# Where values are weighed, maxima computed and sums inverted between the score steps of a 16-head attention

### Which function is being tuned?

```python
scale = 1.0 / jnp.sqrt(D_K)                      # D_K = 64, 16 heads
q = jnp.einsum('bsd,hdk->bhsk', x, w_q)
k = jnp.einsum('bsd,hdk->bhsk', x, w_k)
v = jnp.einsum('bsd,hdk->bhsk', x, w_v)
scores = jnp.einsum('bhqk,bhmk->bhqm', q, k) * scale
weights = jax.nn.softmax(scores, axis=-1)
z = jnp.einsum('bhqm,bhmk->bhqk', weights, v)
z = jnp.transpose(z, (0, 2, 1, 3)).reshape(b, s, h * dk)
z = jnp.einsum('bse,ed->bsd', z, w_o)
...
x = _layernorm(x + (x + z))
...
```

### What does the change do?

`maxima_at` gives two maxima products to each even step from 4 to 12 and to step 13, and one to the other odd steps of 5 to 11. Values are weighed after every odd step, for the steps g-3 and g-2, instead of four steps at once after every fourth. The projections of the next pair lie before and after the scores of steps 0 and 2, in banks 7, 0, 1, 4 instead of 0, 1, 4, 5; the first of them waits until bank 7 is free of the sums. The sums of the previous pair are spread in steps 2 and 6 instead of 4 and 12, and inverted in steps 3 and 14 instead of 8 and 13. ScalarE and VectorE follow that order; ScalarE empties bank 6 after step 1 or 9 instead of 3 or 11.

```diff
--- before.py
+++ after.py
@@ -281,14 +281,16 @@
         ROW = [slice(64, 65), slice(0, 1)]
         N_G = 128
         VW = [QS[1][0], QS[1][1], KH[1][0], KH[1][1]]
-        U_B = (0, 1, 4, 5)
+        U_B = (7, 0, 1, 4)
         F_B = (7, 6, 3, 2)
         V_B = (2, 3, 6, 7)
 
         def maxima_at(t):
 
-            counts = [0, 0, 0, 1, 3, 1, 1, 1, 3, 1, 1, 1, 2, 1, 0, 0]
-            return range(sum(counts[:t]), sum(counts[:t + 1]))
+            first = [0]
+            for x in range(4, 14):
+                first.append(first[-1] + 1 + (x % 2 == 0 or x == 13))
+            return range(first[t - 4], first[t - 3]) if 4 <= t < 14 else range(0)
 
         def pe_l0(e):
             def turned(b):
@@ -409,10 +411,11 @@
                         e.wait_ge(s["a_zero"], 12)
                         if b:
                             e.wait_ge(s["a_yd"], 8)
-                    if nxt and t == 0:
+                    if nxt and t in (0, 2):
+                        if t == 0 and n > n0:
+                            e.wait_ge(s["a_nz"], 2 * (n - 1))
                         e.wait_ge(s["a_mhd"], n + 1)
-                        for u in range(2):
-                            proj(n + 1, u, U_B[u])
+                        proj(n + 1, t, U_B[t])
                     ks, ms = slice(k * 128, (k + 1) * 128), list(maxima_at(t)) if nxt else []
                     for half in range(2):
                         if x:
@@ -422,22 +425,23 @@
                         if t == 0:
                             e.wait_ge(s[f"row{n % 2}"], 32 * (n // 2 + 1))
                         mm(e, PS[:, 2 + half, :], KL[n % 2][a][:, ks], QM[n % 2][a][:, cs], False, True).then_inc(s["a_s"], 1)
-                        if nxt and half == 0 and t in (1, 2):
-                            proj(n + 1, t + 1, U_B[t + 1])
                         if len(ms) > half:
                             natural(n + 1, ms[half])
                     if nxt and t == 14:
                         rows_turned(n + 1)
-                    if x and t % 4 == 0:
-                        for f in range(g - 4, g):
-                            weigh(f)
-                    if x >= 16 and t in (4, 12):
-                        e.wait_ge(s["a_nz"], 2 * (n - 1) + t // 12)
-                        totals(n - 1, t // 12, 7)
-                    for m in ms[2:]:
-                        natural(n + 1, m)
-                for f in range(N_G * (b + 1) - 4, N_G * (b + 1) - 2):
-                    weigh(f)
+                    if x % 2 and x >= 3:
+                        weigh(g - 3)
+                        weigh(g - 2)
+                    if nxt and t in (0, 2):
+                        proj(n + 1, t + 1, U_B[t + 1])
+                    if x >= 16 and t in (2, 6):
+                        if t == 6:
+                            e.wait_ge(s["a_nz"], 2 * (n - 1) + 1)
+                        elif nxt:
+                            e.wait_ge(s["a_low"], 4 * (n + 1) + 1)
+                        else:
+                            e.wait_ge(s["a_nz"], 2 * (n - 1))
+                        totals(n - 1, t // 6, 7)
                 weigh(N_G * (b + 1) - 2)
                 weigh(N_G * (b + 1) - 1)
                 if b == 0:
@@ -510,22 +514,20 @@
                         f = g - N_P
                         e.wait_ge(s["a_pv"], f + 1)
                         e.wait_ge(s["a_add"], 7 * (f // 8) + max(f % 8, 1))
-                    nxt = n + 1 < n0 + 8
-                    if nxt and t == 0:
-                        for u in range(2):
-                            proj(n + 1, u, U_B[u])
                     for half in range(2):
                         e.wait_ge(s["a_s"], 2 * g + half + 1)
                         e.activation(a_P[:, g % N_P, half * 512:half * 512 + 512], PS[:, 2 + half, :],
                                      ACT.Exp).then_inc(s["a_exp"], 1)
-                        if nxt and half == 0 and t in (1, 2):
+                    if x % 8 == 1 and x > 8:
+                        emptied(g // 8 - 1)
+                    if n + 1 < n0 + 8:
+                        if t in (0, 2):
+                            proj(n + 1, t, U_B[t])
                             proj(n + 1, t + 1, U_B[t + 1])
-                    if x % 8 == 3 and x > 8:
-                        emptied(g // 8 - 1)
-                    if nxt and t in (8, 12):
-                        query(n + 1, t // 12)
-                    if nxt and t == 14:
-                        max_rows(n + 1)
+                        if t in (6, 8):
+                            query(n + 1, t // 8)
+                        if t == 14:
+                            max_rows(n + 1)
                 emptied(16 * b + 15)
                 if b == 0:
                     turned(1)
@@ -606,17 +608,17 @@
                 for x in range(N_G):
                     n, t = n0 + x // 16, x % 16
                     nxt = n + 1 < n0 + 8
-                    for u in ((0, 1), (2,), (3,))[t] if nxt and t < 3 else ():
-                        low(n + 1, u, U_B[u])
-                    ms = list(maxima_at(t)) if nxt else []
-                    for m in ms[:2]:
-                        maximum(n + 1, m)
-                    if x >= 16 and t in (8, 13):
-                        quotient = inverse(n - 1, t // 13, 7)
-                    if x >= 16 and t in (8, 9, 13, 14):
-                        pump([quotient], 2 if t in (8, 13) else 1)
-                    for m in ms[2:]:
-                        maximum(n + 1, m)
+                    if nxt and t in (1, 3):
+                        for u in (t - 1, t):
+                            low(n + 1, u, U_B[u])
+                    if nxt:
+                        for m in maxima_at(t):
+                            maximum(n + 1, m)
+                    if x >= 16:
+                        if t in (3, 14):
+                            quotient = inverse(n - 1, t // 14, 7)
+                        if t in (3, 4, 14, 15):
+                            pump([quotient], 2 if t in (3, 15) else 1)
                     pump(slow, 1)
                 if b == 0:
                     turned(1)
```

### Where does the old version spend its time?

How to read it: one execution, slowest core, us unless ns; L and a number is a source line. 1 busy time by engine, 2 the same in 40 slices (tenths; PEclk the granted TensorE clock), 3 DMA queues, 4 the chain that set the end, 5 groups by cost and what they waited for, 6 DMA issues and landing times.

```text
span 2642.5 us, 35259 instructions
## 1 busy us (share of the span) xinstructions
PE 2399.9 (91%) x13520; PEld 1707.8 (65%) x13520; DVE 1683.8 (64%) x3023; ACT 1255.5 (48%) x1967; POOL 895.9 (34%) x474
## 2 busy tenths in 40 slices
PE   8999998999999879899999999999799999995762
PEld 7555545745554559789898888898456666554521
DVE  5666755378675344877534433435788888879968
ACT  4565554255565224344444444444266656562442
POOL 3777775176776450200302210301230000303323
PEclk9999999999999989899999999999899999998885
DMA  2000001000000030000101101000333433310000
GB/s 78 13 19 19 13 13 44 13 13 13 25 13 9 17 120 1 33 1 1 64 1 33 33 5 37 9 1 1 90 88 89 93 86 85 83 34 14 1 1 32
DMA packets 57431, 88.08 MB, mean 33 GB/s; under 512 B 13992, under 2 KB 37808, under 8 KB 57264
## 3 DMA queue, kind: packets, MB, share of 16 engines
q1 hardware_dynamic: 56992, 85.70, 12.3%
q10 hardware_dynamic: 272, 0.13, 0.0%
HBM read 37.16 MB, written 2.10 MB: 15 GB/s over the span
## 4 chain that ended last, share of the span: by engine, by line
PE 75%; DVE 15%; ACT 4%; issue 3%; POOL 1%; DMA 1%; SPq 0%; ACTq 0%; DVEq 0%; POOLq 0%
PE PS L85 74%; DVE m_gl L1095 2%; DVE s_nm L1551 2%; ACT a_P L519 2%; ACT a_QS L469 1%; DVE X L271 1%; DVE st_s L232 1%; DVE x_E L1989 1%; DVE x_rd L1974 1%; POOL f_H L2182 1%; DVE a_nm L566 1%; DVE x_sm L1994 1%; DVE st_r L258 0%; DVE a_QS L552 0%; DVE st_r L262 0%
## 5 line engine op out<-in xcount | busy, mean ns | idle before, releaser
L1095 DVE TENSOR_TENSOR m_gl<-m_g,m_gh 128x512 fp32r<-128x512 f32 x288 | 257.9, 901 | 384.1 <-ACT m_g L934 384.1
L674 POOL TENSOR_TENSOR a_sum<-a_sum,a_P 128x1024 f32<-128x1024 f32 x192 | 455.9, 2374 | 81.5 <-ACT a_P L519 58.7
L519 ACT ACTIVATE a_P<-PS 128x512 f32<-128x512 f32 x512 | 295.4, 597 | 300.3 <-PE PS L85 292.5
L931 ACT ACTIVATE m_gh<-PS,cols 128x512 fp32r<-128x512 f32 x288 | 198.4, 689 | 467.6 <-PE PS L85 467.6
L566 DVE TENSOR_REDUCE a_nm<-PS 128x1 f32<-128x1024 f32 x256 | 302.2, 1215 | 133.0 <-PE PS L85 131.6
L1551 DVE TENSOR_REDUCE s_nm<-PS 128x1 f32<-128x512 f32 x512 | 330.9, 682 | 76.0 <-PE PS L85 73.5
L85 PE MATMUL PS<-m_w2h,m_gh 128*128 128x256 f32 x1152 | 323.7, 281 | 18.9 <-DVE m_gl L1095 18.7
L85 PE MATMUL PS<-m_w2l,m_gh 128*128 128x256 f32 x1152 | 322.2, 280 | 0.0
L85 PE MATMUL PS<-m_w2h,m_gl 128*128 128x256 f32 x1152 | 322.1, 280 | 0.0
L1449 ACT ACTIVATE s_P<-PS 128x1024 f32<-128x1024 f32 x256 | 248.1, 1022 | 106.6 <-PE PS L85 106.2
L85 PE MATMUL PS<-a_QS,a_KH 128*128 128x512 f32 x512 | 224.7, 439 | 17.9 <-ACT a_P L519 16.0
(11 more groups left out here) (286 smaller groups left out, 4187.6 us busy)
## 6 DMA issues: line engine op xcount, KB each, us to landing
m_raw<-in_m_w SPq DMA_DIRECT2D x16, 1024.0 KB, 5.1
s_Q<-s_T SPq DMA_DIRECT2D x128, 128.0 KB, 2.4
s_K<-s_T SPq DMA_DIRECT2D x128, 128.0 KB, 2.4
a_KH<-a_KH SPq DMA_DIRECT2D x64, 128.0 KB, 2.3
a_wr<-in_w_qk SPq DMA_DIRECT2D x16, 256.0 KB, 2.8
X<-in_x SPq DMA_DIRECT2D x4, 512.0 KB, 6.0
a_P<-in_w_v SPq DMA_DIRECT2D x8, 256.0 KB, 5.6
a_P<-in_w_o SPq DMA_DIRECT2D x2, 1024.0 KB, 5.8
```

Source lines behind the costliest of these rows:

```text
L519: e.activation(a_P[:, g % N_P, half * 512:half * 512 + 512], PS[:, 2 + half, :], ACT.Exp).then_inc(s["a_exp"], 1)
L674: e.tensor_tensor(o[:, :], a_P[:, (g - 1) % N_P, :] if k == 1 else o[:, :], a_P[:, g % N_P, :], ALU.add).then_inc(s["a_add"], 1)
L931: e.activation(m_gh[r][:, :], PS[:, 4 + n % 3, :], func, bias=cols[:, bcol:bcol + 1]).then_inc(s["m_gh"], 1)
L1095: e.tensor_tensor(m_gl[r][:, :], m_g0[r][:, :], m_gh[r][:, :].bitcast(F32), ALU.subtract).then_inc(s["m_gl"], 1)
```

### What were the times without the change?

| | before |
|---|---|
| median of three executions | 2649.84 us (2644.34 to 2651.84) |
| profiled execution, its own time | 2644.34 us |
| its span | 2642.5 us |
| TensorE matmul busy | 2399.9 us, 91% |
| VectorE busy | 1683.8 us, 64% |
| ScalarE busy | 1255.5 us, 48% |
| GpSimd busy | 895.9 us, 34% |
| L674, GpSimd sums of exponentials | 455.9 us, 2374 ns each |
| L519, ScalarE exponentials | 295.4 us, 597 ns each |
| L566, VectorE row maxima | 302.2 us, 1215 ns each |

### What did the forecast say?

TensorE, running matmuls in program order and nearly always occupied, was taken to bound the first attention stage. Waits less gains gave +13 us, first and last pairs -7, net +6: 2656 us, range 2632 to 2673.

### Did it help?

Change in run time: +0.59%.

The changed kernel takes 2664.17 us (median of five executions, 2662.79 to 2666.21), the kernel before 2649.84. The ratio is 1.0059, with a 95% interval of 1.0037 to 1.0083: slower by 0.6%, about 14 us. The profiled execution took 2660.77 us with a span of 2658.9.

What follows compares the result with a forecast made beforehand.

Steps and rivals of the forecast that it cites:

- Point 1: First attention stage: TensorE's program order sets the time; of 47.32 us a pair at most 3.5 us are idle.
- Point 2: Weighing two steps at a time hides exponentials nearly everywhere; about 2.2 us of 3.5 idle stay, 1.3 us a pair gained.
- Point 3: Step 3: VectorE's two reciprocals precede the first maximum, so TensorE's step 5 product waits about 2.4 us, in 12 pairs.
- Point 4: The sum: 12 x (2.4 - 1.3) = +13 us, less 7 us from first and last pairs, net +6 us.
- Point 5: Each batch's first pair, without totals, gains 1.3 us, its last, without projections, about 2: together -7 us.
- The other side: Low parts end a step earlier, the step 5 wait nearly vanishes, 22 us gained: 2628 us; faster given 0.25.

Runs made afterwards that it cites:

- the wide bursts: The changed kernel with each pair of 64-column matmuls in the bursts made one 128-column matmul, leaving out half the queries' values and the second head's sums: 2634.57 us.

### Why was the prediction right in its sum, and where its steps were off?

The prediction gave 2656 us (2632 to 2673), a little more likely slower than unchanged; measured were 2664.17 against 2649.84, slower by 0.6% (ratio 1.0059, 1.0037 to 1.0083).

The numbered points below take the prediction's steps in order; a key step is one of the 16 steps of a pair.

**The main cause of the measured outcome.** TensorE goes from 128-column matmuls (scores, projections, maxima products) into bursts of 64-column matmuls (weighing values, spreading sums) ten times a pair of heads instead of four, and each round trip costs it 0.36 us: 3.60 us instead of 1.45 of a pair's time, +2.15 us. The undisturbed pairs became 2.33 us longer (47.32 to 49.65). Splitting every burst once more, with the same matmuls, gave 18 round trips at 6.51 us a pair and 2698.32 us in all; one 128-column matmul in place of every two 64-column ones, in the same places and of the same type (which leaves out half of the queries' values and the second head's sums), let the round trips vanish (2.17 us from before a burst to behind it, where the bare spacing needs 2.165 and the changed kernel 2.53) and took 30 us off, to 2634.57. The Trainium skill, on its page "TensorEngine Tiling (Array Packing)", section "Key Properties", states that a change of the tiling mode, not merely of the tile, drains TensorE. The trace agrees, with 0.36 us for a change there and back.

**Point 1: TensorE's order sets the time, and at most 3.5 us a pair are idle.** Right for the waits: 47.3 us less 42.8 of matmuls at their spacing leave 4.5, of which 1.45 are round trips and 3.1 waits, mostly for exponentials. The prediction's own terms, 47.32 less 44, leave 3.3. Its 44 is more than the 42.8 mainly because it takes each of the four bursts at its busy 3.65 us, where the spacing needs 3.42.

**Point 2: exponentials are hidden better, about 1.3 us gained.** The gain is there, but it was netted against the wrong price. Without the wait in key step 5 the waits of a pair are 1.75 us instead of 3.1, a gain of 1.35 before any round trip. The prediction named "twice as many switches into a burst" among several things in the 2.2 us of idle time that it left standing, which leaves a few tenths for them; six more of them cost 2.15 us. They are ten and not eight, because the matmuls that spread the sums no longer follow a burst of weighing. This is the term that was mis-sized: instead of 1.3 us gained, a pair lost 0.8 in it. With the reciprocals of key step 3 cut short, so that the wait in key step 5 was gone, a pair still took 48.26 us, 0.94 more than before. The price stood in the trace of the kernel before: 4.24 us from the last score ahead of a burst of 16 to the second one behind it, where the bare spacing needs 3.875. And the 1.00 us that the prediction read for four score matmuls holds the way into that burst: at their spacing they take 0.91.

**Point 3: VectorE takes two reciprocals ahead of the first maximum, and the product in key step 5 waits about 2.4 us.** The mechanism is right, the size was not: 1.5 us. (The prediction's own 4.6 less 2.3 is 2.3.) VectorE is through 4.5 us after its last low part, where 4.6 was forecast; but TensorE does not start from the same moment, it is 0.6 us later (it ends its burst at 262.68, VectorE its low parts at 262.04), and has 2.4 us of work from there. Cutting the reciprocals short took the wait away and 20 us off the kernel (2644.46).

**Point 4: the sum.** Errors of opposite sign met, and that the time lies so near the forecast is in part luck: with 2.15 us of round trips added in 16 pairs and nothing else put right, the sum would have been about 2690 us, an estimate. For a steady pair 2.4 - 1.3 = 1.1 us were forecast; 1.5 + 0.8 = 2.3 came. In the ten steady ones this is 23 us. The two pairs of the second batch in which VectorE also normalises tokens behaved otherwise: one became 3.3 us shorter (57.30 to 53.97), as TensorE waits 3.8 us for maxima in it and no longer 7.9; the other became 7.75 us longer (49.21 to 56.96). Which part of the change shortened the first stays open: with the values weighed by twos and the maxima placed as before, that pair took 52.16 us. The second one shows a long wait and a slower clock together. Timeline of TensorE after, then busy times and granted clock (PEclk, after POOL) of 637 to 647 us in the same kernel:

```profile
618.30 0.50 PE L85 MATMUL PS<-a_xh,a_wh 128*128 128x512 f32 x1 [2.40 <-DVE a_Z L582]
638.86 1.22 PE L85 MATMUL PS<-a_KH,a_QS 128*128 128x512 f32 x2 [3.48 <-DVE a_nm L568]
```

```profile
637.00:647.00 10.00, 8.14 (x22) 3.65 (x24) 6.19 (x8) 1.91 (x4) 2.93 (x3) 0.66 0.01 2
```

VectorE's steps of normalisation stand between the reciprocals and the maximum, the wait in key step 5 becomes 3.6 us, and the granted clock is at half, 1.2 GHz, from 637.9 to 644.7, where it averaged 1.00 in the same microseconds before. A second wait, 2.4 us, is new as well: the first projection now goes into bank 7 and waits until the sums there are inverted and multiplied.

**Point 5: the first and last pairs give about 7 us back.** Right in sign and too small: 2 us in the two first pairs, but 5.0 and 5.6 in the last ones of the two batches, where nothing fills the wait for exponentials. There the kernel before waits once in each of three key steps of four, some 0.3 us each time, the one after only in every second. So 23 + 4.4 (the two pairs with normalisation) - 12.6 + 1.2 (the loops start later) = 16 us, the difference of the two spans.

**The other side**, a wait in key step 5 that nearly vanishes and 2628 us, did not come, and could not have: with that wait removed the kernel took 2644.46.

### What carries over to other kernels?

Before work is cut into smaller pieces and woven between other matmuls, read from the trace what the boundary costs: the starts of the last matmul before and the second after a block, less the bare spacing. Here half-width fp32 bursts between full-width matmuls cost 0.36 us each time, as much as one and a half matmuls, and that ate what hidden exponentials gave. And a long operation put ahead of a short one that another engine waits for (two reciprocals ahead of a maximum) costs what the other engine has no work for: lay both engines' work from the same moment side by side, and leave room for other work that may slip in between.

### What did the runs show of the hardware?

- A round trip from fp32r matmuls of 128 columns into fp32 ones of 64 columns, two at a time, and back costs TensorE 0.36 us at 2.4 GHz, as much around a burst of four as of eight or 16: four, six, ten and 18 of them a pair gave 1.45, 2.16, 3.60 and 6.51 us. Between fp32r and fp32 at 128 columns it costs nothing that shows (2.17 us against 2.165).
- A wait can bring the slower clock, and its length alone did not decide it. In the ten steady pairs of each kernel the granted clock fell from 2.4 to 1.2 GHz, for 3.4 us each time, in none with a wait of 1.5 us (the changed kernel), in five with a wait of 2.17 us (the wide bursts) and in two with waits of 2.7 to 3.0 us (values weighed by fours). What else decides stays open. In the wide run the slower clock took 1.6 us from each of the five pairs (48.60 against 46.97 us), part of what the missing round trips had given.
